# A cross-attention and expert-lookup layer on one core: two inverses turned by transposes, and four steps moved in the orders of TensorE and ScalarE

## The chip, the cores and the metric

The kernel runs on one core of a Trainium2 chip. The metric is the device time of one execution in microseconds (us). A core has five engines that run side by side and meet through semaphores: TensorE (PE, with its weight loads shown apart as PEld), VectorE (DVE), ScalarE (ACT), GpSimd (POOL) and SyncE (SP), which here only issues DMAs.

## What is computed

The input x has 64 sequences of 64 tokens of 256 values (4096 tokens); each token also has 64 context values. In the reference's terms, cut to what matters:

```python
n   = layernorm(x)
q   = n @ Wq.T                                # 16 heads of 16
k,v = split(ctx @ Wkv_expand.T)               # 256 each
att = softmax(causal(q k^T / 4)) v            # within one sequence of 64
x1  = x + tanh(g_xattn) * att @ Wout.T
h   = silu(layernorm(x1) @ W_up.T + b_up)     # 1024 wide
h   = h @ W_down.T + b_down                   # 128 wide
sx,ix ; sy,iy = top_8 of the 45 similarities of (h @ W_q.T) with the keys, 8 heads, two halves
s,e = top_8 of sx[:,None] + sy[None,:]        # 8 experts of 2048 per head
z   = silu((h . down_embed[e]) * softmax(s))
out = x1 + tanh(g_ffn) * sum(z * up_embed[e])
```

## The kernel before

The 4096 tokens are 32 tiles of 128. The kernel is a software pipeline in turns; in a regular turn five tiles are in work at once. `L` loads and normalizes tile i, `A` does the attention of tile i-1, `Fw` the up and down projections, the dense product of h with all 2048 experts and the similarities of tile i-2, `B` the top-k and the indices of tile i-3, and `Ct` the lookup and the output of tile i-4. In the first and last turns some stages are missing (`A`, `Fw`, `B` or `Ct` is then None). Each engine has its own order of the steps of a turn, written out by hand in its `turn` function; an engine never runs a step ahead of one that stands before it in its order, so a step that waits holds up all behind it. Eight PSUM banks are shared; a step that writes a bank waits until the reader of its last content is done.

The steps that the change and the prediction touch, by the line numbers of the kernel before:

- On PE: `gather` (L948) fetches the looked-up products z by 192 small matmuls with one-hot matrices in four parts, `scores` (L998, L1003), `probs_T` (L1041, the transposes of the attention probabilities P), the down projection (L1128, into bank bD), `dense` (L1015, four products of 512 experts each, from hT), the product with the values (L1151), the turning of `r_wide` (the inverses of the softmax sums, L1155, as a product with the identity), `similarity` (L1023), `scatter` (L969, 192 small matmuls that spread the gated values `uc` over a coefficient matrix), `output` (L1067, with Wout), the out product (L1203, coefficients with up_embed), `up` (L982).
- On ACT: `exps` (L474), `expert_exp` (L514, ex), `zt` (L573, the tanh of the gate; it waits for zp of DVE), `hT` (L577, copies the down projection's bank with its bias; dense waits for it), `z_copy` (copies dense's banks to z, L427), `coef_copy` (copies the scatter's banks), `up_silu` (L434).
- On DVE: `gathered` (L643), zp (L796), u (L809), `coef_parts` (L664, uc), `best_keys` (L683, L686), gates of the slots (L697, L701), one-hots (L656, L765), searches (L708 to L716), `decode` (L728 on), the residual (L722, reads the out product).
- On POOL: `rstd`, `rstdb` (L368, L371), and the two steps that split z, zl (L381) and zll (L383). zl waits for the fourth part of z from ACT, for DVE to be past `sums` (L686) and, where the turn has `A` and `L`, for DVE's later normalizations of those tiles (L879, L875).

The steps `hT` and `z_copy` end with `then_inc` on the semaphores that PE and POOL wait for; on ACT the regular turn runs

```python
exps(1); expert_exp(B); zt; hT; probs_T(0), probs_T(1) ...
```

Of the kernel before, what the change touches and what calls it, by code (L numbers as in the profile page):

```python
# [37 lines left out]
def flamingo_layer(nc, x, ctx_512, g_xattn, g_ffn, Wq, Wkv, Wout, W_up, b_up, W_down, b_down, W_r,  # L38
                   keys, down_embed, up_embed, out):
    F, H, U = mybir.dt.float32, mybir.dt.bfloat16, mybir.dt.uint32  # L40
    ALU, ACT, AX = mybir.AluOpType, mybir.ActivationFunctionType, mybir.AxisListType
# [7 lines left out]
    with es:  # L49
# [7 lines left out]
        ident = sb("ident", [128, 128])  # L57
# [43 lines left out]
        r_wide = sb("r_wide", [128, HEADS, HD])  # L101
# [42 lines left out]
        zp = sb("zp", [128, Q])  # L144
# [279 lines left out]
        def _(act):  # L424
            def turn(L, A, Fw, B, Ct, side):
# [63 lines left out]
                def z_copy(n):  # L489
                    if n == 0:  # L490
                        Fw.free2("g_pe3")
                        Fw.free2("zll_ok")
                    Fw.wait(f"z_pe{n}")
                    copy(z[:, 1 - side, :, 4 * n:4 * n + 4], bS[n % 2][:, :].rearrange("r (c t) -> r t c", c=4), f"z_sb{n}")
# [71 lines left out]
                    up_tanh(1)  # L566
                if A:
                    exps(1)
                if B and not B.last:
                    expert_exp(B)  # L570
                if Ct:
                    Ct.wait("zp_ok")
                    nc.scalar.activation(zt[:, :], zp[:, :], ACT.Tanh, scale=0.5).then_inc(S["zt_ok"], 1)  # L573
                if Fw:
                    Fw.wait("hid_pe")
                    Fw.free("z_pe3")
                    nc.scalar.activation(hT[:, :], bD[:, 0:TILE], ACT.Identity, bias=bdn_sb[:, 0:1],  # L577
                                         scale=1.0 if Ct else 0.5).then_inc(S["hid_sb"], 1)
                if A:
                    probs_T(0)  # L580
                    probs_T(1)
                    A.wait("rinv_ok")
                    A.free("rT_pe")
                    copy(r_wide[:, :, :], rinv[:, :].unsqueeze(2).to_broadcast([128, HEADS, HD]), "rw_ok")
# [13 lines left out]
                if Fw:  # L598
                    similarities(0)
                    similarities(1)  # L600
                    z_copy(2)
                if B and B.last:
                    slots_sm()
                if Ct:
# [2 lines left out]
                    coef_copy(2)  # L607
                if Ct:
                    coef_copy(3)
                if Fw:  # L610
                    z_copy(3)
                if B and not B.last:
                    slots_sm()
# [290 lines left out]
        def _(pe):  # L904
# [22 lines left out]
            def turn(L, A, Fw, B, Ct, side):  # L927
# [79 lines left out]
                def dense(n):  # L1007
                    Fw.wait("hid_sb")
                    if n >= 2:
                        Fw.wait(f"z_sb{n - 2}")  # L1010
                    elif A:
                        A.wait(f"exp{n}")
                    for m in range(4):
                        c = 4 * n + m
                        last = mm(bS[n % 2][:, 128 * m:128 * m + 128], deT[:, R * c:R * c + R], hT[:, :], start=True, stop=True)  # L1015
                    last.then_inc(S[f"z_pe{n}"], 1)
# [95 lines left out]
                if Ct and not Ct.last:  # L1112
                    for k in range(1, 4):
                        gather(Ct, cs, k)
                if A:
                    probs_T(0)
                if A and not Fw:
                    for n in WUP[2:]:
# [1 line left out]
                if Fw:  # L1120
                    if A:
                        A.wait("q_sb")
                    if Fw.t == 0:
                        pe.wait_ge(S["wT_dve"], 8)
                    for c in range(DUP // 128):
                        if c % 4 == 0:
                            Fw.wait(f"act{c // 4}")
                        last = mm(bD[:, 0:TILE], WdT[:, c, :], up_act[:, c, :], start=(c == 0), stop=(c == DUP // 128 - 1))  # L1128
                    last.then_inc(S["hid_pe"], 1)
                if A:  # L1130
                    probs_T(1)
                if A and not Fw:
# [8 lines left out]
                if A:  # L1141
                    A.wait("pt_sb0")
                    A.wait("pt_sb1")
                    A.wait("v_sb1")
                    A.wait("q_sb")
                    if Fw:
                        Fw.wait("hid_sb")
                    for a in range(2):
                        for s in range(2):
                            for j in range(4):  # L1150
                                mm(bD[32 * j:32 * j + 32, 128 * a + 64 * s:128 * a + 64 * s + 64],  # L1151
                                   v_diag[:, s, 4 * a + j, :, :].rearrange("p o d -> p (o d)"), PT[:, 4 * a + j, 64 * s:64 * s + 64], start=True, stop=True)
                    A.wait("rw_ok")
                    for a in range(2):
                        last = mm(bD[:, 256 + 128 * a:384 + 128 * a], r_wide[:, 8 * a:8 * a + 8, :].rearrange("q h d -> q (h d)"), ident[:, :],  # L1155
                                  start=True, stop=True)
                    last.then_inc(S["rT_pe"], 1)
                if A and not Fw:
                    transpose_weights(WDN[1])
# [9 lines left out]
                    output()  # L1169
                if Fw and Fw.t > 0:  # L1170
                    dense(2)
                if B and B.last:
                    slots_T()
                    for k in range(4):
                        gather(B, side, k)
# [8 lines left out]
                if A and not Fw:  # L1184
                    for n in DE:
                        transpose_weights(n)
                if Fw:
                    dense(3)
                if B and not B.last:
                    slots_T()  # L1190
# [49 lines left out]
```

## Time and profile before

| what | us |
|---|---|
| median of three runs | 1219.14 (1218.63, 1219.14, 1222.22) |
| the profiled execution, its own time as the page gives it: its span from the first to the last instruction | 1223.7 |
| PE busy | 1143.9 (93% of the span) |
| DVE busy | 1036.6 (85%) |
| ACT busy | 765.2 (63%) |
| POOL busy | 332.4 (27%) |
| mean granted clock of TensorE | 0.978 of full speed |

The page lists no time of the profiled execution beside its span; that span is 4.6 us above the median of the runs, so what is worked out on it is a difference, and is put on the median. Busy shares are means over the whole span. The engines wait for each other in every turn, so what a step is worth is read from the waits inside one turn and from the chain that ended last.

### The profile page before, as it was taken

What the parts mean: (1) busy time and instruction counts of PE and PEld (TensorE: products, weight loads), DVE (VectorE), ACT (ScalarE), POOL (GpSimd) and SP (SyncE); (2) the same over time, 40 slices, a digit from 0 to 9 for tenths busy, and PEclk for the clock granted to TensorE, in tenths of its full rate; (3) what the DMA queues carried; (4) which work ended last, traced back from release to release, by engine and by line L of the source; (5) the groups of instructions that cost most, each with busy time, mean ns of one, the idle gap of its engine ahead of it and who ended that gap; (6) DMA issues with size and microseconds to landing.
All of it is one profiled execution on the core that took longest, in us unless ns stands there. A gap on an engine that the chain in (4) does not pass through costs nothing. (4 is left out here: it accounts for less than half of the span.)

```text
span 1223.7 us, 47668 instructions
## 1 busy us (share of the span) xinstructions
PE 1143.9 (93%) x19004; PEld 1026.9 (84%) x19004; DVE 1036.6 (85%) x4238; ACT 765.2 (63%) x2602; POOL 332.4 (27%) x149
## 2 busy tenths in 40 slices
PE   6876999999999999999999999999999999999968
PEld 4765888888889888888988888888888898888857
DVE  3477889988888898888999888879889889988992
ACT  5656666667766666766666677656676766667411
POOL 4130333321233332123333122333212333320220
PEclk9987999999999999999999999999999999999988
DMA  8034655644554564456465445645445645643581
GB/s 221 11 100 117 151 104 130 151 119 121 134 151 99 134 150 117 112 144 125 108 151 138 120 116 149 145 88 151 124 114 135 151 110 124 150 123 104 142 188 28
DMA packets 304948, 154.53 MB, mean 126 GB/s; under 512 B 282735, under 2 KB 295895, under 8 KB 296535
## 3 DMA queue, kind: packets, MB, share of 16 engines
q1 hardware_dynamic: 304727, 151.47, 50.9%
q8 instruction: 152, 2.49, 0.8%
q14 instruction: 69, 0.57, 0.1%
HBM read 79.62 MB, written 4.72 MB: 69 GB/s over the span
## 5 line engine op out<-in xcount | busy, mean ns | idle before, releaser
L368 POOL TENSOR_TENSOR rstd<-veps,minus_half 128x1 f32<-128x1 f32 x32 | 67.9, 2123 | 713.6 <-DVE veps L851 713.6
L1203 PE MATMUL bank<-ue,coef 128*128 128x256 f32 x1024 | 233.9, 382 | 1.4 <-ACT coef L427 1.4
L1203 PEld LDWEIGHTS bank<-ue,coef 128*128 128x128 f32 x1024 | 191.6, 192 | 25.6 <-ACT coef L427 1.6
L948 PEld LDWEIGHTS bank<-z,hot_rT 128*128 128x128 bf16 x1984 | 150.4, 96 | 22.3 <-issue 22.3
L969 PEld LDWEIGHTS bank<-uc,hot_r 128*128 128x128 bf16 x5952 | 152.4, 96 | 15.2 <-issue 15.1
L969 PE MATMUL bank<-uc,hot_r 128*128 128x32 bf16 x5952 | 155.8, 176 | 9.3 <-issue 8.4
L1015 PEld LDWEIGHTS bank<-hT,deT 128*128 128x128 f32 x1024 | 128.3, 194 | 38.7 <-ACT hT L577 29.8
L948 PE MATMUL bank<-z,hot_rT 128*128 128x32 bf16 x1984 | 156.5, 177 | 1.0 <-DVE picked L643 1.0
L948 PE MATMUL bank<-zl,hot_rT 128*128 128x32 bf16 x1984 | 155.7, 177 | 0.8 <-issue 0.8
L948 PE MATMUL bank<-zll,hot_rT 128*128 128x32 bf16 x1984 | 155.7, 177 | 0.0
L1015 PE MATMUL bank<-hT,deT 128*128 128x128 f32 x1024 | 134.3, 280 | 22.7 <-ACT hT L577 22.7
L474 ACT ACTIVATE P<-bank,smax 128x64 f32<-128x64 f32 x512 | 152.4, 349 | 4.2 <-DVE smax L671 3.8
L948 PEld LDWEIGHTS bank<-zl,hot_rT 128*128 128x128 bf16 x1984 | 151.0, 96 | 1.0 <-issue 0.9
L948 PEld LDWEIGHTS bank<-zll,hot_rT 128*128 128x128 bf16 x1984 | 150.7, 96 | 0.0
L643 DVE TENSOR_TENSOR picked<-bank,hot_c 64x256 f32<-64x256 f32 x256 | 108.1, 422 | 47.2 <-PE bank L948 36.8
L427 ACT ACTIVATE coef<-bank 128x512 f32<-128x512 f32 x128 | 76.5, 598 | 109.0 <-PE bank L969 109.0
L664 DVE TENSOR_TENSOR uc<-hot_c,u_h 64x1024 bf16<-64x1024 bf16 x192 | 131.6, 685 | 3.3
L381 POOL TENSOR_TENSOR zl<-z 128x2048 f32<-128x2048 f32 x32 | 116.2, 3630 | 49.5 <-ACT z L427 22.7
L982 PE MATMUL bank<-xn2T,WupT 128*128 128x128 f32 x1024 | 124.9, 275 | 0.0
L474 ACT ACTIVATION_READ_ACCUMULATOR P<-bank,smax 128x1 f32 x512 | 124.0, 242 | 0.0
L982 PEld LDWEIGHTS bank<-xn2T,WupT 128*128 128x128 f32 x1024 | 121.6, 192 | 2.5 <-issue 0.8
L383 POOL TENSOR_TENSOR zll<-zl 128x2048 bf16<-128x2048 f32 x32 | 116.1, 3629 | 2.5
(161 smaller groups left out, 2269.4 us busy)
## 6 DMA issues: line engine op xcount, KB each, us to landing
hot_rT<-expert_rows SPq DMA_DIRECT2D x62, 1024.0 KB, 6.3
xt<-in_x SPq DMA_DIRECT2D x32, 128.0 KB, 2.4
out<-x1k SPq DMA_DIRECT2D x32, 128.0 KB, 2.2
ct<-in_ctx SPq DMA_DIRECT2D x32, 64.0 KB, 2.2
ue<-in_L_ffn_up_embed SPq DMA_DIRECT2D x1, 2048.0 KB, 13.4
z<-in_L_ffn_W_up SPq DMA_DIRECT2D x1, 1024.0 KB, 7.9
expert_rows<-r_h SPq DMA_DIRECT2D x64, 8.0 KB, 1.8
WupT<-expert_rows SPq DMA_DIRECT2D x1, 1024.0 KB, 4.8
```

The source lines that it names most:

```text
L368: nc.gpsimd.tensor_tensor(rstd[:, :], veps[:, :], minus_half[:, :], ALU.pow).then_inc(S["rstd_ok"], 1)
L381: nc.gpsimd.tensor_tensor(zl[:, 1 - side, :, :], z[:, 1 - side, :, :], top_half(z[:, 1 - side, :, :]), ALU.subtract).then_inc(S["zl_ok"], 1)
L383: nc.gpsimd.tensor_tensor(zll[:, 1 - side, :, :], zl[:, 1 - side, :, :], top_half(zl[:, 1 - side, :, :]), ALU.subtract).then_inc(S["zll_ok ...
L427: nc.scalar.activation(dst, src, ACT.Copy, scale=scale).then_inc(S[done], 1)
L474: last = nc.scalar.activation(P[:, h, :], bS[half][:, SEQ * n:SEQ * n + SEQ], ACT.Exp, bias=smax[:, h:h + 1], accum_out=rsum[:, h:h + 1])
L643: last = nc.vector.tensor_tensor(picked[rows, k % 2, :, :], (late_gather_banks if Ct.late else gather_banks)[k][rows, :].rearrange("s (q h ...
L664: last = nc.vector.tensor_tensor(uc[rows, n, :, C * half:C * half + C].rearrange("s q (c b) -> s q c b", b=2), hot_c[rows, :, :].rearrange ...
L948: last = mm(bank[:, 32 * (q - 16 * k):32 * (q - 16 * k) + 32], (last_rT_parts if T.last else hot_rT_parts)[k // 2][:, q % (Q // 2), :], pa ...
L969: last = mm(bank[:, 32 * (q - 16 * k):32 * (q - 16 * k) + 32], (last_r_parts if Ct.last else hot_r_parts)[k // 2][:, q % (Q // 2), :], uc[ ...
L982: last = mm(bank[:, 128 * m:128 * m + 128], WupT[:, k, 128 * c:128 * c + 128], xn2T[:, k, :], start=(k == 0), stop=(k == 1))
L1015: last = mm(bS[n % 2][:, 128 * m:128 * m + 128], deT[:, R * c:R * c + R], hT[:, :], start=True, stop=True)
L1203: last = mm(bG0[:, 0:DM], coef[:, c, :, :].rearrange("r h q -> r (h q)"), ue[:, c, :], start=(c == 0), stop=(c == C - 1))
```

## The change

It changes no arithmetic of ACT, DVE or POOL, and no DMA. Five edits:

1. ACT: where `Fw` and `Ct` are both there, hT stands right behind `exps(1)`, ahead of ex and zt. Where there is no `Ct`, ex still comes first.
2. ACT: the fourth `z_copy` stands behind the third, ahead of the copies of the coefficients.
3. PE: the first half of `probs_T` stands behind the down projection instead of ahead of it.
4. PE: the two products that turn `r_wide` become transposes.
5. PE: the fourth `dense` stands behind the third, ahead of the scatter, instead of behind `output`.

```diff
--- before.py
+++ after.py
@@ -566,16 +566,18 @@
                     up_tanh(1)
                 if A:
                     exps(1)
-                if B and not B.last:
+                if B and not Ct:
                     expert_exp(B)
-                if Ct:
-                    Ct.wait("zp_ok")
-                    nc.scalar.activation(zt[:, :], zp[:, :], ACT.Tanh, scale=0.5).then_inc(S["zt_ok"], 1)
                 if Fw:
                     Fw.wait("hid_pe")
                     Fw.free("z_pe3")
                     nc.scalar.activation(hT[:, :], bD[:, 0:TILE], ACT.Identity, bias=bdn_sb[:, 0:1],
                                          scale=1.0 if Ct else 0.5).then_inc(S["hid_sb"], 1)
+                if B and Ct and not B.last:
+                    expert_exp(B)
+                if Ct:
+                    Ct.wait("zp_ok")
+                    nc.scalar.activation(zt[:, :], zp[:, :], ACT.Tanh, scale=0.5).then_inc(S["zt_ok"], 1)
                 if A:
                     probs_T(0)
                     probs_T(1)
@@ -599,6 +601,8 @@
                     similarities(0)
                     similarities(1)
                     z_copy(2)
+                if Fw and Ct:
+                    z_copy(3)
                 if B and B.last:
                     slots_sm()
                 if Ct:
@@ -607,7 +611,7 @@
                     coef_copy(2)
                 if Ct:
                     coef_copy(3)
-                if Fw:
+                if Fw and not Ct:
                     z_copy(3)
                 if B and not B.last:
                     slots_sm()
@@ -1112,7 +1116,7 @@
                 if Ct and not Ct.last:
                     for k in range(1, 4):
                         gather(Ct, cs, k)
-                if A:
+                if A and not (Fw and Ct):
                     probs_T(0)
                 if A and not Fw:
                     for n in WUP[2:]:
@@ -1127,6 +1131,8 @@
                             Fw.wait(f"act{c // 4}")
                         last = mm(bD[:, 0:TILE], WdT[:, c, :], up_act[:, c, :], start=(c == 0), stop=(c == DUP // 128 - 1))
                     last.then_inc(S["hid_pe"], 1)
+                if A and Fw and Ct:
+                    probs_T(0)
                 if A:
                     probs_T(1)
                 if A and not Fw:
@@ -1152,8 +1158,7 @@
                                    v_diag[:, s, 4 * a + j, :, :].rearrange("p o d -> p (o d)"), PT[:, 4 * a + j, 64 * s:64 * s + 64], start=True, stop=True)
                     A.wait("rw_ok")
                     for a in range(2):
-                        last = mm(bD[:, 256 + 128 * a:384 + 128 * a], r_wide[:, 8 * a:8 * a + 8, :].rearrange("q h d -> q (h d)"), ident[:, :],
-                                  start=True, stop=True)
+                        last = nc.tensor.transpose(bD[:, 256 + 128 * a:384 + 128 * a], r_wide[:, 8 * a:8 * a + 8, :].rearrange("q h d -> q (h d)"), ident[:, :])
                     last.then_inc(S["rT_pe"], 1)
                 if A and not Fw:
                     transpose_weights(WDN[1])
@@ -1169,6 +1174,8 @@
                     output()
                 if Fw and Fw.t > 0:
                     dense(2)
+                if Fw and Ct:
+                    dense(3)
                 if B and B.last:
                     slots_T()
                     for k in range(4):
@@ -1184,7 +1191,7 @@
                 if A and not Fw:
                     for n in DE:
                         transpose_weights(n)
-                if Fw:
+                if Fw and not Ct:
                     dense(3)
                 if B and not B.last:
                     slots_T()
```

PE in a regular turn, from behind the last gather to the out product, before (bank is PSUM, the second operand's names are those of the code; x8 is eight instructions of one kind):

```order
L1041 MATMUL bank<-ident,P 128x128 x4
L1128 MATMUL bank<-up_act,WdT 128x128 x8
L1041 MATMUL bank<-ident,P 128x128 x4
L1015 MATMUL bank<-hT,deT 128x128 x8
L1151 MATMUL bank<-PT,v_diag 32x64 x16
L1155 MATMUL bank<-ident,r_wide 128x128 x2
L1023 MATMUL bank<-simW,hT 128x360 x2
L1015 MATMUL bank<-hT,deT 128x128 x4
L969 MATMUL bank<-uc,hot_r 128x32 x192
L1067 MATMUL bank<-WoT,oT 128x256 x2
L1015 MATMUL bank<-hT,deT 128x128 x4
```

And now:

```order
L1132 MATMUL bank<-up_act,WdT 128x128 x8
L1045 MATMUL bank<-ident,P 128x128 x8
L1019 MATMUL bank<-hT,deT 128x128 x8
L1157 MATMUL bank<-PT,v_diag 32x64 x16
L1161 MATMUL bank<-ident,r_wide 128x128 x2
L1027 MATMUL bank<-simW,hT 128x360 x2
L1019 MATMUL bank<-hT,deT 128x128 x8
L973 MATMUL bank<-uc,hot_r 128x32 x192
L1071 MATMUL bank<-WoT,oT 128x256 x2
L1033 MATMUL bank<-ident,sm_in 128x128 x2
```

The eight transposes of P now stand together behind the down projection, and dense's last four stand with its third ahead of the scatter L973 (L969 before), no longer behind `output`.

ACT in a regular turn, from behind the exponentials to the copies of z and of the coefficients, before:

```order
L514 ACTIVATE ex<-dif 128x64
L573 ACTIVATE zt<-zp 128x64
L577 ACTIVATE hT<-bank,bdn_sb 128x128
L427 ACTIVATE PT<-bank 128x2x256 x2
L427 ACTIVATE r_wide<-rinv 128x256
L427 ACTIVATE z<-bank 128x128x4 x2
L427 ACTIVATE rT<-bank 128x256
L427 ACTIVATE sims<-bank 128x360 x2
L427 ACTIVATE z<-bank 128x128x4
L427 ACTIVATE coef<-bank 128x32x16 x4
L427 ACTIVATE z<-bank 128x128x4
L502 ACTIVATE c_sm<-bank 64x128
```

And now:

```order
L574 ACTIVATE hT<-bank,bdn_sb 128x128
L514 ACTIVATE ex<-dif 128x64
L580 ACTIVATE zt<-zp 128x64
L427 ACTIVATE PT<-bank 128x2x256 x2
L427 ACTIVATE r_wide<-rinv 128x256
L427 ACTIVATE z<-bank 128x128x4 x2
L427 ACTIVATE rT<-bank 128x256
L427 ACTIVATE sims<-bank 128x360 x2
L427 ACTIVATE z<-bank 128x128x4 x2
L427 ACTIVATE coef<-bank 128x32x16 x4
```

hT has passed ex and zt, and the copies of z are done ahead of those of coef.

ACT in the last turn that has `Fw` (it has no `A`, and its tile comes down the pipeline as the last), before:

```order
L427 ACTIVATE x1k<-x 128x256
L514 ACT_TABLE_LOAD
L514 ACTIVATE ex<-dif 128x64
L573 ACTIVATE zt<-zp 128x64
L577 ACTIVATE hT<-bank,bdn_sb 128x128
L427 ACTIVATE z<-bank 128x128x4 x2
L427 ACTIVATE sims<-bank 128x360 x2
L427 ACTIVATE z<-bank 128x128x4
L427 ACTIVATE coef<-bank 128x32x16 x4
L427 ACTIVATE z<-bank 128x128x4
```

And now:

```order
L427 ACTIVATE x1k<-x 128x256
L574 ACTIVATE hT<-bank,bdn_sb 128x128
L514 ACT_TABLE_LOAD
L514 ACTIVATE ex<-dif 128x64
L580 ACTIVATE zt<-zp 128x64
L427 ACTIVATE z<-bank 128x128x4 x2
L427 ACTIVATE sims<-bank 128x360 x2
L427 ACTIVATE z<-bank 128x128x4 x2
```

Here hT, which needs PE's down projection, stands ahead of the load of the function table, of ex and of zt, and the fourth copy of z stands ahead of the copies of coef.

## Rows read from the trace of the kernel before

**Rows 1.** Busy time in windows (columns: PE, PEld, DVE, ACT, POOL, granted clock, DMA share)

```profile
132.59:599.70 467.11, 454.66 (x7686) 409.44 (x7685) 416.12 (x1718) 309.84 (x1054) 132.92 (x53) 1.00 0.54 129
599.70:635.34 35.64, 34.88 (x594) 31.54 (x593) 32.15 (x134) 23.79 (x82) 10.23 (x5) 1.00 0.52 128
635.34:1137.97 502.63, 489.54 (x8273) 441.52 (x8273) 446.88 (x1846) 333.01 (x1133) 141.09 (x56) 1.00 0.53 129
...
551.88:555.30 3.42, 3.42 (x50) 3.06 (x46) 2.31 (x3) 1.09 (x2) 1.98 (x1) 0.50 0.36 69
```

**Rows 2.** PE's waits between 132.59 and 1137.97 (in total, times, longest)

```profile
PE bank L1015 <- ACT hT L577: 21.3, 28, 0.9
```

**Rows 3.** PE in the turn from 599.70 (start, us, what, idle before)

```profile
606.20 0.50 PE L998 MATMUL bank<-causal,ident_h 64*64 64x512 bf16 x4
...
611.73 1.95 PE L1128 MATMUL bank<-up_act,WdT 128*128 128x128 f32 x16
...
615.01 2.05 PE L1015 MATMUL bank<-hT,deT 128*128 128x128 f32 x16 [0.73 <-ACT hT L577]
...
617.58 0.71 PE L1155 MATMUL bank<-ident,r_wide 128*128 128x128 f32 x4
```

**Rows 4.** ACT in the same turn and at the start of the next

```profile
605.01 1.24 ACT L434 ACTIVATE up_act<-bank,bup_sb 128x128 f32<-128x128 f32 x4
...
614.44 0.26 ACT L573 ACTIVATE zt<-zp 128x64 f32<-128x64 f32 x1 [0.73 <-DVE zp L796]
614.61 0.35 ACT L577 ACTIVATE hT<-bank,bdn_sb 128x128 f32<-128x128 f32 x1
...
634.99 1.06 ACT L427 ACTIVATE top_rep<-topi 128x1024 bf16<-128x1024 uint32 x1 [1.13 <-DVE topi L716]
```

**Rows 5.** DVE in the same turn

```profile
608.90 0.86 DVE L643 TENSOR_TENSOR picked<-bank,hot_c 64x256 f32<-64x256 f32 x2 [0.59 <-PE bank L948]
...
615.99 4.22 DVE L664 TENSOR_TENSOR uc<-hot_c,u_h 64x1024 bf16<-64x1024 bf16 x6
...
634.93 0.48 DVE L722 SCALAR_TENSOR_TENSOR x1k<-bank,gates,x1k 128x256 f32<-128x256 f32 x1
```

**Rows 6.** DVE's waits: L722 between 132.59 and 1137.97, L830 over the whole span

```profile
DVE x1k L722 <- PE bank L1203: 4.8, 9, 1.2
...
DVE oT L830 <- ACT rT L427: 10.9, 3, 4.9
```

**Rows 7.** ACT in the last turn with Fw

```profile
1142.61 1.28 ACT L514 ACT_TABLE_LOAD   x1
...
1149.30 0.26 ACT L573 ACTIVATE zt<-zp 128x64 f32<-128x64 f32 x1 [5.15 <-DVE zp L796]
1150.13 0.37 ACT L577 ACTIVATE hT<-bank,bdn_sb 128x128 f32<-128x128 f32 x1 [0.57 <-PE bank L1128]
```

**Rows 8.** POOL in that turn

```profile
1161.92 3.60 POOL L381 TENSOR_TENSOR zl<-z 128x2048 f32<-128x2048 f32 x1 [22.71 <-ACT z L427]
1165.60 3.60 POOL L383 TENSOR_TENSOR zll<-zl 128x2048 bf16<-128x2048 f32 x1
```

**Rows 9.** DVE in that turn

```profile
1156.93 0.69 DVE L686 TENSOR_TENSOR sums<-top 128x512 f32<-128x512 f32 x1
...
1158.30 2.48 DVE L656 TENSOR_SCALAR hot_rT<-hot_rT,p_iota 128x4096 bf16<-128x4096 bf16 x2
...
1166.17 3.08 DVE L728 TENSOR_SCALAR ab_i<-besti 128x64 uint32<-128x64 uint32 x1
1169.17 0.18 DVE L730 TENSOR_SCALAR ab_i<-besti 128x64 uint32<-128x64 uint32 x1
```

**Rows 10.** The chain that ended last, inside the last but one scatter

```profile
1190.69 1.63 issue
1192.32 3.46 PE bank L969 x127
1195.78 1.62 issue
```

## The prediction

> **What bounds the kernel now.** I read the windows first, then the waits, then one regular turn engine by engine, then the end of the program.
>
> The windows give the size of a turn. The regular turn that starts at 599.70 lasts 35.64 us, and the 28 turns from 132.59 to 1137.97 last 467.11 + 35.64 + 502.63 = 1005.38 us [rows 1]. Twenty-eight turns of 35.64 would be 997.92, so stretched turns hold only 7.46 us in all. In the regular turn PE is busy for 34.88 us and DVE for 32.15; by the busy share PE would be called the bound.
>
> The waits name what the change aims at: in each of the 28 turns PE stands before `dense` for ACT's hT, 21.3 us together, 0.9 at most [rows 2]; 0.73 in the regular turn [rows 3]. hT is late because it stands behind zt, and zt had itself been idle for 0.73 waiting for DVE's zp [rows 4].
>
> Does that wait set the turn? I follow what comes late next. At the end of the turn ACT's top_rep waits 1.13 for DVE's last search [rows 4]. From there ACT runs without a pause until the second `up_silu`, whose end is 605.01 + 1.24 = 606.25. PE's `scores`, issued from 606.20 on [rows 3], need that step's bank for their second half. Behind them stands the second part of `gather`, and DVE waits 0.59 for it at 608.90 [rows 5]. From 608.90 DVE works on through zp, u, `coef_parts` (615.99 + 4.22 = 620.21) to its searches at the turn's end, with only short waits, none of them for PE. So a closed loop runs DVE searches, ACT, PE's `scores`, DVE, and hT and `dense` are not on it. PE's wait at `dense` is slack of PE: taken away there, it comes back at `scores`.
>
> **The change part by part, regular turns.** PE's transposes of P only change places with the down projection, so their busy time is the same. hT (0.35 us) and ex fit into the 0.73 that ACT was idle before zt [rows 4], so zt, which waits for zp, does not move. The third and fourth `z_copy` together delay no reader: the copies of coef wait for the scatter. POOL's zl waits in these turns for later normalizations on DVE, so it does not start earlier for the earlier copy. If that cover went, a copy of coef would be late by one copy of z, and the lead worked out below would shrink by as much.
>
> PE gains the 0.73, and half of the 0.71 that the four passes on `r_wide` took [rows 3]: a transpose in one pass for each two, 0.35. It does `dense`'s fourth part, half of the 2.05 for two parts, 1.03 us, before the scatter. So it comes to the scatter 0.73 + 0.35 - 1.03 = 0.05 us earlier, and there it waits for uc, which DVE finishes at 620.21 [rows 5] as before. The scatter and `output` stay where they are, and the out product starts about 1.03 us earlier. In the regular turn its reader, the residual, starts at 634.93 as DVE comes to it [rows 5], without a wait: the lead of 1.03 is handed on to the next turn, up to `scores`, and ends there. **A regular turn stays 35.64.**
>
> The lead pays in stretched turns. In 9 of the 28 DVE waits for the out product at the residual, 4.8 us together, 1.2 at most [rows 6]. A lead of 1.03 covers all but about 0.2 of that, 4.6. The upper end is the whole excess, 7.46; for the lower I take half of the 4.6, 2.3, since the stalls of PE's instruction stream need not fall in the same places. I take **-5.0**, near the lower of the two sums because the profiled span, 1223.7, is 4.6 us above the median: the usual execution has somewhat fewer of these stretches.
>
> **First turns.** Three times DVE's oT waits for ACT's copy of the turned inverses, 10.9 us together [rows 6]. The chain through them loses 0.35 each time: **-1.0**, between 0 and -1.0.
>
> **The last turn with `Fw`.** There is no `A`, so ACT has nothing to do in the place where the regular turn has exponentials. Before, ACT had loaded the function table at 1142.61 while it waited, and gave zt at 1149.30; hT came at 1150.13, when PE's down projection was done [rows 7]. Now hT is first, and cannot start before 1150.13; behind it come 0.37 for hT, 1.28 for the table, 0.26 for ex, then zt: about 1152.0 if each waits for the other's end, a tenth or so less as they overlap. zt is late by 2.6, and u, uc and all on DVE up to `sums` with it.
>
> Then POOL. In this turn zl waits only for z and `sums`. Before, it started at 1161.92, when the fourth copy of z came [rows 8]; `sums` had ended at 1156.93 + 0.69 = 1157.62 [rows 9]. Now the copy is early, so zl starts with `sums`, at 1157.62 + 2.6 = 1160.2; with 3.60 each and the 0.08 between them, zl and zll last until 1167.5. Just then DVE comes to its copy, products and comparisons (L697, L701, L656).
>
> What does POOL's step do to them? The row on L728 shows it: a 128x64 step, whose neighbour L730 takes 0.18, took 3.08 from 1166.17, until 1169.2 [rows 9], which is the end of zll, 1165.60 + 3.60 [rows 8]. DVE's step stood until POOL's was over. So I take L656 as held until 1167.5; its 2.48 [rows 9] end at 1170.0, not at 1158.30 + 2.48 = 1160.78: 9.2 later. L728 then meets no POOL step and gets back 2.9. **+6.3.** Ends: -0.3 if L656 slips in before zl (2.6 - 2.9), +9.2 if L728's 2.9 don't come back. I take 6.3, as the row on L728 shows both: a held step waits until POOL's is over, and a DVE step without POOL beside it is short. DVE has no wait of its own behind this, so it passes to the lookups of the last tiles.
>
> The Trainium skill, "SBUF — State Buffer", section "Who interferes with whom", says that VectorE and GpSimd share a pair of ports as an exclusive lock, and that casts, tensor_scalar steps and steps with two SBUF inputs contend for it. The row on L728 agrees with it (3.08 against 0.18).
>
> **The end.** In the scatter of the last but one tile PE stood twice for nothing that the profile shows, 1.63 and 1.62, with 127 matmuls (254 instructions with their weight loads) between [rows 10]. A scatter has 384 instructions, so one or two such boundaries fall in it. With four PE instructions fewer in each turn they fall elsewhere. I take one less, **-1.6**, between -3.3 (none) and +1.6 (one more).
>
> **Sum.** -5.0 - 1.0 + 6.3 - 1.6 = -1.3 us, from the median 1219.14 to 1217.8. The ends add up to -12.1 (7.46 + 1.0 + 0.3 + 3.3) and +8.5 (-2.3 + 9.2 + 1.6): 1207.0 to 1227.6. About 0.3% (3.7 us) is what a measurement of this kernel can tell from no change; the forecast lies within it.
>
> **Rivals.**
>
> *The last turn is cheap.* If POOL's early start meets DVE in other steps than the long ones, that term is -0.3 and the sum -7.9: **1211.2**, faster. For it: whichever step starts first is not held, and L656 needs only to start ahead of zl. Against: other DVE steps stand between `sums`, at 1157.62, and L656, at 1158.30 [rows 9], while zl is released by `sums` itself.
>
> *The wait was on the path after all.* Then each regular turn loses the 0.73 to 0.9, 21.3 in all [rows 2]: about **1197**. For it: PE's 34.88 of 35.64. Against: the loop above, and DVE's residual, which starts without a wait.
>
> *Slower by the clock.* PE's wait moves from `dense` to `scores`, among the small matmuls of `gather`. In one stretched turn TensorE's granted clock was at half, 1.2 of 2.4 GHz, for 3.42 us [rows 1], which is 1.7 us of lost work, while in the regular turn with the wait at `dense` it stayed full. If the new wait brings such a fall, the lead of 1.03 covers part and 0.7 us of the turn stays. It decides from about 7 turns on, where 7 x 0.7 = 4.9 lifts the sum to +3.6; in every turn it is 28 x 0.7 = 19.6, **1237**, in every second **1228**. Against: the old wait, as long, left the clock full.
>
> The Trainium skill, "TensorE: Matmul & The Clock Gate", "Part 4: PE-mode transpose", says that a transpose doesn't count as PE-busy in the same way as a product. By that rule the two new transposes, with the eight of P now in one row, could bring this fall. The rows don't bear it out so far: each regular turn has eight transposes of P and a granted clock of 1.00.
>
> *Slower by the last turn.* With the dear end of it (+9.2) and half of the stretches kept (-2.3 for -5.0), and the stalls at the end as they are, the sum is +5.9: **1225.0**.
>
> *The change doesn't do what it says.* The rows of the order show each step moved. If a transpose took two passes as the product did, PE would come 0.3 later to the scatter and the first turns gain nothing, 1 to 2 us: inside the range.
>
> **Chances.** Forecast (within 3.7 us) 0.45; cheap last turn 0.28; wait on the path 0.07; clock 0.09; dear last turn 0.11. So faster 0.35, within 0.45, slower 0.20. The range leaves out the 0.07 of 1197, most of the clock's 0.09 and the far corners of the sum: 1209 to 1227.
>
> **What would show it.** Right: the regular turn 35.6 in the windows; PE's wait for hT gone and one of up to 1 us for `up_act` at `scores`; the residual's waits for the out product nearly gone; zt of the last `Fw` turn behind a table load, zl right behind `sums` there, and a long L656, L697 or L701 beside it. Wrong: a regular turn of 35.0 or less (the wait was on the path); granted clock of one half in many regular turns; DVE steps of their usual length beside zl in the last turn.

## The result and the profile after

| | before | changed |
|---|---|---|
| median of 15 runs each, us | 1219.63 (1218.33 to 1222.78) | 1224.09 (1217.31 to 1226.82) |
| ratio to before | | 1.0028, 95% interval 1.0017 to 1.0040 |
| span of the profiled execution, us | 1223.7 | 1221.9 |
| its granted clock | 0.978 | 0.979 |

The changed kernel is slower by 0.28%, 3.4 us by the ratio and 4.5 by the medians. The two profiles say the opposite: the profiled span is 1.8 us shorter. The time of each execution is its span plus 1.7 us (1223.59 for the profiled execution of the changed kernel, with 1221.9). So the profile of before, 1223.7, stands for an execution of 1225.4, longer than any of the 15; the median execution of before has a span of about 1217.9. This is the key to the result, and the first experiment turns on it.

The windows of the changed kernel, cut at the starts of DVE's one-hot hot_c (columns as in [rows 1]): the 28 regular turns, the last turn with `Fw`, the turn after it, and the end.

```profile
131.95:1129.08 997.13, 970.18 (x16488) 867.87 (x16488) 897.48 (x3694) 660.53 (x2267) 283.76 (x112) 1.00 0.54 130
1129.08:1171.33 42.25, 32.69 (x591) 30.18 (x591) 37.92 (x134) 14.11 (x31) 8.84 (x3) 0.84 0.49 118
1171.33:1188.08 16.75, 8.54 (x296) 7.88 (x292) 14.30 (x34) 1.43 (x6) 0.00 (x0) 0.80 0.78 199
1188.08:1221.90 33.82, 26.97 (x448) 23.89 (x448) 12.07 (x27) 4.92 (x9) 0.00 (x0) 0.85 0.25 42
```

The regular turns lost 1005.38 - 997.13 = 8.2 us against [rows 1], and a granted clock of 1.00 shows that the new transposes cost no clock. The last turn with `Fw`, called the late turn below, was 35.47 in the profile of before and is 42.25 now: 6.8 us more.

PE's waits in the 28 regular turns, where [rows 2] had 21.3 us before `dense`:

```profile
PE bank L973 <- issue: 14.1, 33, 0.6
PE bank L1002 <- ACT up_act L434: 12.4, 25, 0.6
```

The wait for hT is gone. In its place PE waits for the second `up_silu` at `scores` (L1002, up to 0.6), and about 0.4 at the scatter (L973, 33 times, for nothing that the profile names). DVE's wait at the residual of [rows 6] does not appear any more in this stretch. A regular turn takes 35.60 us, as before; only the last of the 28, which has no `L`, is shorter, 34.94.

Now the last turn with `Fw`. ACT, with the idle time before each step in brackets:

```profile
1141.50 0.37 ACT L574 ACTIVATE hT<-bank,bdn_sb 128x128 f32<-128x128 f32 x1 [7.84 <-PE bank L1132]
1141.88 1.28 ACT L514 ACT_TABLE_LOAD   x1
1143.18 0.26 ACT L514 ACTIVATE ex<-dif 128x64 f32<-128x64 f32 x1
1143.34 0.24 ACT L580 ACTIVATE zt<-zp 128x64 f32<-128x64 f32 x1
```

POOL in that turn:

```profile
1151.81 3.60 POOL L381 TENSOR_TENSOR zl<-z 128x2048 f32<-128x2048 f32 x1 [21.08 <-DVE sums L690]
1155.48 3.60 POOL L383 TENSOR_TENSOR zll<-zl 128x2048 bf16<-128x2048 f32 x1
```

And DVE, from its wait for zt on:

```profile
1143.61 0.22 DVE L813 SCALAR_TENSOR_TENSOR u<-zt,zp 128x64 f32<-128x64 f32 x1 [2.80 <-ACT zt L580]
...
1151.92 3.57 DVE L701 CAST sm_in<-rc_i 128x128 f32<-128x128 uint32 x1
1155.41 3.75 DVE L705 TENSOR_TENSOR sm_in<-ex,exr 128x64 f32<-128x64 f32 x2
1159.08 2.47 DVE L660 TENSOR_SCALAR hot_rT<-hot_rT,p_iota 128x4096 bf16<-128x4096 bf16 x2
...
1166.97 0.17 DVE L732 TENSOR_SCALAR ab_i<-besti 128x64 uint32<-128x64 uint32 x1
```

ACT stands 7.84 us at hT with the table still to load, and DVE waits 2.80 for zt, where it was 0.32. zl starts when `sums` end, not when z comes [rows 8]. The cast took 3.57 and ends with zl; the two products took 3.75 together, the first 0.21 and the second 3.62, and the second ends with zll; the one-hots of L660 run after that. The first step of the decode, 3.08 in [rows 9], takes 0.17. This is the course that the prediction gave, but for the steps that were held: it had named the one-hots, and it was the cast and the second product. In sum: 2.5 more for zt, 7.3 - 0.5 = 6.8 for the cast and the products, 2.9 back at the decode, and 0.4 that the prediction did not have, as the turn's first step, hot_c, took 2.20 instead of 1.79: 6.8.

### The profile page after: what moved, and what is told of

It is laid out like the page before. It is cut to its first block and busy times, and to the rows that moved or that the text cites. A ratio compares the mean times of both kernels' runs of the same rounds, so it can differ in the third digit from the quotient of the medians.

```text
span 1221.9 us, 47540 instructions
## 1 busy us (share of the span) xinstructions
PE 1136.9 (93%) x18940; PEld 1012.7 (83%) x18940; DVE 1043.1 (85%) x4238; ACT 758.5 (62%) x2602; POOL 332.2 (27%) x149
## 5 line engine op out<-in xcount | busy, mean ns | idle before, releaser
L973 PE MATMUL bank<-uc,hot_r 128*128 128x32 bf16 x5952 | 155.8, 177 | 21.4 <-issue 21.0
L973 PEld LDWEIGHTS bank<-uc,hot_r 128*128 128x128 bf16 x5952 | 152.5, 96 | 27.3 <-issue 27.1
L1019 PEld LDWEIGHTS bank<-hT,deT 128*128 128x128 f32 x1024 | 122.0, 192 | 7.8 <-ACT hT L574 0.6
L1019 PE MATMUL bank<-hT,deT 128*128 128x128 f32 x1024 | 125.1, 275 | 0.5 <-ACT hT L574 0.5
```

What stands on the lines that cost most here:

```text
L973: last = mm(bank[:, 32 * (q - 16 * k):32 * (q - 16 * k) + 32], (last_r_parts if Ct.last else hot_r_parts)[k // 2][:, q % (Q // 2), :], uc[ ...
```

## The experiments

Each run lists its time against the kernel before on the same chip. The windows below are those of the table above: 28 regular turns, last turn with `Fw`, next turn, end.

### Was the profile of before typical?

No edit: the kernel before, profiled once more. 

> The kernel before, unchanged, profiled once more. Theory A (the profile of before that the prediction was made from was an unusually long execution): the 28 regular turns take 997.9 to 1000.5 us instead of 1005.4, the span is 1217 to 1220 us, and DVE waits less than 2 us at the residual for the out product in them. Theory B (that profile was typical and the changed kernel lost its time elsewhere): again about 1005 us for the 28 turns and a span of 1222 to 1225.

Measured: 1221.55 us, span 1219.7. Its windows:

```profile
134.78:1134.99 1000.21, 975.65 (x16548) 879.84 (x16547) 896.43 (x3693) 665.86 (x2267) 284.26 (x112) 1.00 0.53 130
1134.99:1170.46 35.47, 31.79 (x683) 29.88 (x681) 33.65 (x134) 14.00 (x31) 8.44 (x3) 1.00 0.56 136
1170.46:1186.10 15.64, 6.31 (x202) 5.74 (x202) 14.31 (x33) 1.44 (x6) 0.00 (x0) 0.56 0.72 203
1186.10:1219.74 33.64, 26.27 (x448) 23.29 (x448) 12.07 (x27) 4.92 (x9) 0.00 (x0) 0.90 0.25 45
```

The 28 regular turns hold 1000.21, not 1005.38. The two turns of 37.9 and 38.3 us in the first profile are 36.1 and 35.6 here. These two turns alone hold 5.0 of the 7.46 us of stretch in the first profile, and their last figures but two show why:

```profile
526.24:564.16 37.92, 36.27 (x594) 32.59 (x593) 32.34 (x134) 24.55 (x83) 11.01 (x5) 0.95 0.56 132
777.90:816.22 38.32, 36.70 (x594) 33.00 (x593) 32.27 (x134) 24.90 (x83) 11.50 (x5) 0.96 0.57 133
```

In the first of them PE paused for hT, and again inside the scatter:

```profile
541.54 0.60 PE L1015 MATMUL bank<-hT,deT 128*128 128x128 f32 x3 [0.74 <-ACT hT L577]
...
550.76 2.25 PE L969 MATMUL bank<-uc,hot_r 128*128 128x32 bf16 x81 [0.89 <-issue]
```

Then TensorE's granted clock stood at 0.50, its lower level, for 3.4 us [rows 1]. The other turn has pauses of 0.74 and 0.86 and then 3 us at 0.50. In the second profile, and in both of the changed kernel, no regular turn has such a fall. So theory A holds, but for one of its signs (DVE's waits for the out product are 3.2 us, not under 2): the stretches that the change can cover are about 3 us in this execution, where the first profile had 8. On three chips the spans of 69 executions of the kernel before lie between 1215.1 and 1223.6; the profile that the prediction used, 1223.7, is longer than all of them.

### The late turn, and its two halves

The changed kernel with the old places of hT, z's copy and dense's part in the turn that has no `A`:

```diff
-                if Fw and Ct:
+                if Fw and Ct and A:
                     z_copy(3)
...
-                if Fw and Ct:
+                if Fw and Ct and A:
                     dense(3)
...
-                if B and Ct and not B.last:
+                if B and Fw and Ct and A:
                     expert_exp(B)
-                if Ct:
+                if Ct and Fw and A:
                     Ct.wait("zp_ok")
```

(with ex, zt and the others in their old places for the remaining turns). 

> The changed kernel, with the old places of hT, of the fourth copy of z and of dense's fourth part in the one late turn that has Fw and no A. Theory A (the loss is in that turn: 2.8 us for hT ahead of the table load, and 7.3 us of DVE steps held by POOL, less 2.9 given back): that turn takes 35.5 instead of 42.2 us, the time falls by 6.5 to 7 us against the changed kernel, to 1216.5 to 1218.5, ratio to the kernel before 0.997 to 0.999. Theory B (the loss comes from the regular turns, PE's new wait at the scores): the time stays at 1223 to 1225, ratio 1.002 to 1.004.

Measured: 1213.39 us, ratio 0.9942 (0.9930 to 0.9954), late turn 35.96, next turn 15.48. Theory B falls. The time is 4 us better than theory A expected; the section on the end says where that lies.

Only hT back. 

> The changed kernel with only hT in its old place (behind ex and zt) in the late turn without A; the early fourth copy of z stays. Theory A (two separate losses): zt is no longer late, 2.8 us come back, DVE's copy and product are still held by zl and zll, the turn takes about 39.4 us and the time is 1221 to 1222, ratio 1.001. Rival (the lateness of zt alone makes the overlap with POOL): the turn takes about 35.5 us and the time is 1217 to 1218.

Measured: 1220.67 us, ratio 1.0007 (0.9997 to 1.0016), late turn 39.85. DVE's rows in it:

```profile
1150.54 3.57 DVE L704 CAST sm_in<-rc_i 128x128 f32<-128x128 uint32 x1
1154.03 3.75 DVE L708 TENSOR_TENSOR sm_in<-ex,exr 128x64 f32<-128x64 f32 x2
```

zt is on time and the cast and a product are held all the same: the losses are separate, and the rival (zt's lateness makes the overlap) falls.

Only z's copy and dense's part back. 

> The changed kernel with only the fourth copy of z and dense's fourth part in their old places in the late turn without A; hT stays ahead of the table load, ex and zt. Theory A: zl starts late again, DVE's copy and product take 0.2 and 0.4 us, the first step of the decode stands about 2.9 us behind zll as before, zt is late by 2.8: the turn takes about 38.3 us and the time is 1219.5 to 1221, ratio 1.000 to 1.001. Rival (hT's place is the whole loss): the turn still takes 41 us or more, time 1223 to 1224.

Measured: 1216.18 us, ratio 0.9966 (0.9954 to 0.9978), late turn 38.09. DVE's rows:

```profile
1152.81 0.19 DVE L701 CAST sm_in<-rc_i 128x128 f32<-128x128 uint32 x1
1152.93 0.36 DVE L705 TENSOR_TENSOR sm_in<-ex,exr 128x64 f32<-128x64 f32 x2
...
1161.10 3.27 DVE L732 TENSOR_SCALAR ab_i<-besti 128x64 uint32<-128x64 uint32 x1
```

The turn is as expected (38.3 expected), the time 3 to 5 us better, again by the end.

Nothing back, but one more wait on POOL:

```diff
                     Fw.wait("sums_ok")
+                    if not A:
+                        B.wait("hotrT1")
```

> The changed kernel with one more wait: in the one turn with Fw and no A, POOL's zl also waits for DVE's one-hots. hT and all else as in the changed kernel. Theory A (POOL holds DVE's copy and product): the copy takes 0.2 and the product 0.4 us instead of 3.6 and 3.8, the first step of the decode stands 1 to 2 us behind zll, the turn takes about 37 instead of 42.2 us; 5 us less, and up to 3 more if PE's late product there also caused the stalls at the end: 1216 to 1219.5. Rival (the two steps were long for another reason, or zl's own lateness costs as much): 1222 or more.

Measured: 1216.82 us, ratio 0.9946 (0.9927 to 0.9965), late turn 37.46. POOL and DVE there (POOL's rows are on other lines by two):

```profile
1157.90 3.60 POOL L383 TENSOR_TENSOR zl<-z 128x2048 f32<-128x2048 f32 x1 [24.28 <-DVE hot_rT L662]
1161.58 3.60 POOL L385 TENSOR_TENSOR zll<-zl 128x2048 bf16<-128x2048 f32 x1
```

```profile
1154.86 0.18 DVE L703 CAST sm_in<-rc_i 128x128 f32<-128x128 uint32 x1
1154.97 0.36 DVE L707 TENSOR_TENSOR sm_in<-ex,exr 128x64 f32<-128x64 f32 x2
...
1163.14 2.09 DVE L734 TENSOR_SCALAR ab_i<-besti 128x64 uint32<-128x64 uint32 x1
```

A wait added to POOL alone takes the kernel from 1.0028 (1.0020 on another chip) to 0.9946. The late turn gives 4.8 us of that and the next turn 1.0; the rest was not followed turn by turn. With no step of POOL beside them, the copy and the products take 0.18 and 0.36: it was POOL's overlap, nothing in the steps. So the rival falls. In their place the first step of the decode stands until zll ends, 1165.2. The next turn is 15.72 instead of 16.75, which the section on the end takes up.

### The parts alone

The transposes alone, on the kernel before. 

> The kernel before with the fourth edit alone (the two products that turn the inverses become transposes). PE gains 0.27 to 0.35 us a turn, but comes to the scatter early only to wait for uc, so regular turns stay. Theory A (the edits work only together: the lead arises when dense's fourth part is moved into the time that the others free): 0.5 to 1.5 us faster through the first turns, ratio 0.9985 to 1.000. Rival (each edit gives its own share): 2 to 3 us, ratio 0.998.

Measured: 1216.42 us, ratio 0.9957 (0.9941 to 0.9973): both theories expected too little. The profiled execution is the longest of its seven (1222.49), and two of its turns (38.29 and 38.09, granted clock 0.96) have a fall of the clock, so its regular turns (1004.49) say little of the others.

hT and the transposes of P alone, in the turns with `A`. 

> The kernel before with hT and the transposes of P moved in the turns that have A, Fw and Ct, and nothing else. PE's wait for hT goes, and PE waits longer for uc before the scatter; the out product starts as before. Theory A: no lead, 1219 to 1221, ratio 0.999 to 1.001. Rival: the 0.7 us of each turn are given back in the stretched turns, 1215 to 1217, ratio 0.996.

Measured: 1226.84 us, ratio 1.0032 (1.0016 to 1.0048): slower, which neither theory had. Its profile has three regular turns of 38.3 to 38.5 us (1007.71 for the 28); DVE waits again for the out product and for `output`:

```profile
DVE x1k L727 <- PE bank L1210: 5.7, 10, 1.3
...
DVE x L866 <- PE bank L1072: 4.9, 4, 1.8
```

That there is no lead is as theory A had it. What makes it slower shows in PE's own waits over the 28 turns:

```profile
PE bank L974 <- issue: 33.6, 34, 1.3
```

The pause of 0.7 for hT is gone, and PE now pauses about 1.0 before the scatter in each turn. In six of the 28 turns, the three long ones among them, the granted clock then falls to half for a stretch (0.91 to 0.96 over the turn), where the two profiles of before have two such turns and none. The clock over the whole execution agrees: 0.965 to 0.979 in the twelve runs of this variant, 0.976 to 0.983 in the 23 of the kernel before on the same chip. This is the rival *slower by the clock* of the prediction, in a variant. In the changed kernel dense's fourth part fills most of that pause (0.4 is left), and the clock is 1.00 in the regular turns of both its profiles. No run varies the length of the pause alone, so that it brings the falls is likely, not shown.

dense's fourth part and z's copy alone, in the turns with `A`. 

> The kernel before with dense's fourth part ahead of the scatter and the fourth copy of z early, in the turns that have A, Fw and Ct, and nothing else. PE has no free time there: the scatter starts about 0.85 us later in each turn, output ends 0.85 later, and DVE's x, which has about 0.55 us to spare behind it, is late by 0.3 a turn. Theory A: 28 times 0.3, about 8 us slower, 1226 to 1230, ratio 1.005 to 1.008. Rival (the spare time of DVE behind output is larger): the out product still starts where it did, no change, 0.999 to 1.001.

Measured: 1223.66 us, ratio 1.0010 (1.0000 to 1.0021). A regular turn takes 35.78, 0.15 more, not 0.3; the residual's waits for the out product are gone, which can give back what that costs. Between the two theories, nearer to the rival.

All edits but the transposes, with the old places in the late turn. 

> The variant with all old places in the late turn, but the inverses turned by products as before. PE comes to the scatter 0.3 us later than with the transposes, after uc is there. Theory A (the transposes make the place for dense's fourth part): the regular turn grows to 35.7 to 35.8, or 3 to 5 us over 28, ratio 0.997 to 1.000. Rival (DVE's spare time behind output hides it): regular turns 35.6, the loss is the first turns' 1 us, ratio 0.994 to 0.997.

Measured: 1218.73 us, ratio 0.9983 (0.9972 to 0.9994). Regular turns stay at 35.6 (997.36 for 28), as the rival said, but the loss against the variant with the transposes is 6 us, not 1. Of that, 3.8 us lie in the end (35.16 against 31.38) and 2.4 ahead of the first regular turn, where the two profiles of before differ by 2.2. So the time is in theory A's range, but not for its reason.

### The end

The variant with the old places once more, on the chip of the last run, for comparison. 

> The changed kernel with all old places in the late turn without A, once more, on the chip of the others. Ratio to the kernel before 0.993 to 0.996; late turn 35.5 to 36; regular turns 35.6, 28 of them 997 to 999.

Measured: 1212.58 us, ratio 0.9938 (0.9921 to 0.9955), late turn 35.92, 28 regular turns 997.03, all as expected. The chain that ended last, in the last but one scatter, first in the variant without transposes, then in this one:

```profile
1182.26 1.43 PE bank L976 x51
1183.68 1.87 issue
1185.56 3.42 PE bank L976 x127
1188.98 1.69 issue
1190.67 0.55 PE bank L976 x14
...
1191.89 10.02 PE bank L1214 x32
```

```profile
1179.70 3.03 PE bank L976 x115
1182.72 1.21 issue
1183.94 2.10 PE bank L976 x77
...
1186.71 8.86 PE bank L1213 x32
```

With the products, two stalls of together 3.6 us, after 51 and 127 matmuls, as in [rows 10]; with the transposes one, after 115. So it is in all the runs: two stalls, 3.1 to 3.6 us together, in each profile of a kernel with the products (both of before, hT and P alone, dense alone, no transposes), one of 0.65 to 1.2 in each variant with the transposes, the transposes alone among them. The place goes with how many instructions PE has behind it: the transposes save 64 matmuls with their 64 weight loads over the kernel, and the first stall comes 64 matmuls later, 51 + 64 = 115, whatever else was moved. The second falls out of this scatter (51 + 127 + 64 is more than its 192). The last row of each is the out product behind it, 32 matmuls, and it depends on the clock: 10.02 us at a granted clock of 0.71, 8.86 at 0.81, and 7.17 at 1.00 in the variant with only z's copy and dense's part back. So of the 3.8 us between these two profiles about 2.4 are the stalls and 1.2 the clock. Together with the next turn (15.5 to 15.7 us where the one-hots are on time, 16.75 in the changed kernel) this is where the variants are better than expected.

The changed kernel itself again, on the same chip. 

> The changed kernel itself once more, beside its variants on one chip. Regular turns 35.6 us and 997 to 999 for 28 of them; the late turn without A 42.2. For the end (from the start of the last turn but one on: 50.55 us in the first profile, 46.3 with the old places in the late turn): theory A (PE, held until DVE's product was done, comes late to what stands behind it, and the stalls at the end are a consequence): again 49.5 to 51. Theory C (the stalls there fall by chance): 46 to 49. Time 9 to 11 us above the variant with the old places under A, 6 to 8 under C.

Measured: 1223.65 us, ratio 1.0020 (1.0006 to 1.0035), 11.1 us above the variant. 28 regular turns 997.54, late turn 42.90, next turn 16.68, end 32.28: together 48.96 for the last two. That is just inside theory C's range, while the 11.1 is what theory A asked for: between the theories. The chain of the first profile of the changed kernel shows what it has there:

```profile
1186.78 1.40 issue
1188.19 3.23 PE bank L973 x115
1191.41 2.60 issue
1194.02 2.18 PE bank L973 x77
```

One stall, at the same place, but of 2.60 us (2.14 in the second profile), and 1.40 before the scatter. The 1.40 (1.24) is DVE's uc, late because a one-hot of the last tile waits for its indices:

```profile
1182.56 1.29 DVE L660 TENSOR_SCALAR deT<-deT,p_iota 128x4096 bf16<-128x4096 bf16 x1 [1.18 <-DMA deT<-expert_rows]
```

That DMA stands on SP's queue. In the changed kernel:

```profile
1160.43 9.86 SPq L332 DMA_TRANSPOSE hot_r<-hot_rT  x2
...
1171.82 2.41 SPq L315 DMA_DIRECT2D expert_rows<-r_h  x2
```

and in the variant with the old places:

```profile
1150.81 10.04 SPq L332 DMA_TRANSPOSE hot_r<-hot_rT  x2
...
1164.50 1.10 SPq L315 DMA_DIRECT2D expert_rows<-r_h  x2
```

The transposing DMAs wait for the one-hots that POOL held up, and are issued until 1170.3, 1.5 us before the write of the last tile's indices (L315); with the old places it is 3.7 us. From the start of that write to the issue of the gather that needs it are 3.66 us in the changed kernel (3.62 in its second profile) and 2.35 with the old places, and all behind comes 1.1 to 1.2 later. The write's own issue took 2.41 only in the first profile, 1.10 in the second, so it is not that alone. With zl held back, 2.0 us lie between, the gather comes 2.70 after the write, and the next turn is 15.72. That the write stands behind the transposes in flight fits these rows; no run moves these DMAs alone. Why the one stall is about twice as long in both profiles of the changed kernel as in the variants was not settled.

### A version that beats both

The changed kernel with hT back in the late turn, and zl held until the one-hots:

```diff
+                    if not A:
+                        B.wait("hotrT1")
```

> The changed kernel with hT in its old place in the late turn and zl held until DVE's one-hots; the early fourth copy of z stays. Nothing is late there, and POOL runs beside DVE's searches: zl starts about 1.1 us earlier than in the kernel before, so the first step of the decode stands 1.1 us less, and the late turn takes 34.4 to 34.8 us. Theory A: 0.8 to 1.5 us faster than the variant with all old places, ratio to the kernel before 0.992 to 0.995. Rival (the end doesn't hang on the late turn's DVE alone): the same time as that variant.

Measured: 1212.72 us, ratio 0.9932 (0.9913 to 0.9952), late turn 34.97. The turn is 0.95 shorter than with all old places, but the times are not to be told apart (1212.58): theory A's gain is not shown, and the rival stands. Both beat the kernel before by 0.6 to 0.7% and the changed one by 0.8 to 0.9%.

## Why the prediction was wrong

Predicted 1217.8, range 1209 to 1227; measured 1224.09, in the range, and by the ratio within 0.3%, but slower by an amount clear of the noise where a small gain was forecast. Term by term, from the second profile of before (span 1219.7, an execution 1.2 us above the median of its chip) to the two of the changed kernel (1221.9 and 1222.2):

| term | predicted | measured |
|---|---|---|
| up to the first regular turn | -1.0 | -2.8, -2.0 (134.78 to 131.95, 132.83) |
| 28 regular turns | -5.0 | -3.1, -2.7 |
| last turn with `Fw` | +6.3 | +6.8, +7.4 |
| the turn after it | 0 | +1.1, +1.0 |
| end | -1.6 | +0.2, -1.4 |
| sum | -1.3 | +2.2, +2.5 |

The start differs by 2.2 us between the two profiles of before alone, so its row decides nothing. Of the 3.5 to 3.8 us by which the sum was off, about 2 lie in the 28 turns, 0.5 to 1.1 in the late turn, 1.0 to 1.1 in the next and 0.2 to 1.8 in the end, less 1.0 to 1.8 at the start. The transposes that its term rests on save 0.27 a turn (0.44 for two, 0.71 for the products), not 0.35.

- **What bounds the kernel.** Right. The regular turn is 35.60; PE's wait went to `scores`, for `up_silu`, as the loop of searches, ACT, `scores` and DVE had it. The rival at 1197 is out, and so is the clock for the changed kernel: 1.00 over the regular turns. It came true only in a variant, hT and P alone.
- **The lead in stretched turns: the step that failed.** That the lead of the out product covers the residual's wait was right; the residual's waits of [rows 6] are gone. But the size, 5.0, came from one execution. The prediction saw that the span was 4.6 above the median of the runs (6.3, with the 1.7 around it) and took only a little off for it; most of that excess was in the very turns that the change was to shorten, 5.0 us of it in two turns in which the clock fell. [rows 1] had shown one of these falls, and the prediction used it for a rival, but not for the size of the stretches. The execution of the second profile had 3 us to give, 0.7 of it in the last of the 28 turns. The lead itself fits: turns with such a fall take 37.9 to 38.3 in the kernel before, 37.1 to 37.2 in two variants with all the edits in the regular turns.
- **The last turn with `Fw`.** Right in mechanism and nearly in size: 2.5 for zt (2.6 predicted), DVE's steps held by POOL, the 2.9 given back. The steps that were held were the cast and the second product, not the one-hots, and the price was nearly the same (6.8 for 6.6).
- **What is late next: missed.** The one-hots' readers are the transposing DMAs on SP's queue, and behind those stand the last tile's indices: +1.1 for uc. The prediction said only that the delay passes on.
- **The end.** Right as a mechanism: with four PE instructions fewer a turn, one stall instead of two, which pays 1.9 to 2.9 us in every variant. In the changed kernel itself the one stall was 2.60 and 2.14 against 3.14 for the two in the second profile of before, a gain of 0.5 and 1.0. The rest of the row is the out product behind it, 9.61 and 8.56 us against 8.86, by the granted clock (0.74, 0.83, 0.81), which the prediction did not have in its sum.

The rival *slower by the last turn*, 1225.0, comes nearest. It had the stretches halved, 2.3, which is near what they were, nothing gained at the end, which is near what there was, and the last turn too dear, 9.2. That it comes so near is in part luck: the 1.8 to 2.4 that it had too much there stand for the 1.1 of the next turn, which it did not have, and part of the rest.

The Trainium skill's "SBUF — State Buffer", "Who interferes with whom", which the prediction weighed for the late turn, says that VectorE and GpSimd share a pair of ports as an exclusive lock. It is borne out here by four runs: the cast and the products take 3.57 and 3.75 us beside POOL, and 0.18 to 0.19 and 0.36 without.

## What to carry to other kernels

A reordering that is right for the regular turn has to be looked at in the turns where a stage is missing: there the work that hid it is gone, and a guard on that stage decided here between 1.0028 and 0.994. Before a gain is sized from stretched turns in one profile, set that execution's time against the runs, and look at the granted clock of those turns: if the execution is long, the stretches may be the reason, and they are not in the median. An earlier release of work on GpSimd is a cost when VectorE's steps come beside it that it holds; here these were a cast (3.57 us for 0.18), a product of two operands (3.62 for 0.21) and the first step of the decode (3.08 for 0.18).

## What was not expected

- DVE and POOL took turns: the cast was held until zl's end (3.57), then the first product passed between zl and zll (0.21), and the second was held until zll's end (3.62); the longer one-hots behind were free.
- Two products a turn become transposes, in all 64 matmuls of 19004 fewer, and that edit alone makes the kernel 0.43% faster. About 2 to 3 us of its 5 to 6 are the stall less at the end; the rest was not settled.
- Executions of one and the same kernel on one chip lay within about 7 us (spans 1215.1 to 1222.3 in 23 runs of before on one chip). The three longest had a granted clock of 0.978 to 0.979, the shortest 0.985.
